# Delta-rule attention on one core: the Newton step on the triangular inverse becomes a Newton step on the solution in the scan, and the last doubling level builds one triangle only

**Trace summary.** How to read it: one execution, slowest core, us unless ns; L and a number is a source line. 1 busy time by engine, 2 the same in 40 slices (tenths; PEclk the granted TensorE clock), 3 DMA queues, 4 the chain that set the end, 5 groups by cost and what they waited for, 6 DMA issues and landing times. The chain is left out here.

```text
span 2674.1 us, 46789 instructions
## 1 busy us (share of the span) xinstructions
PE 2397.0 (90%) x16648; PEld 2224.0 (83%) x16648; DVE 1786.9 (67%) x3446; ACT 1123.2 (42%) x2316; POOL 756.6 (28%) x691
## 2 busy tenths in 40 slices
PE   6688999989889899988999989889998699989998
PEld 6688888888888888888888888888888588878887
DVE  5677777777777767776777787777777243544354
ACT  1334444544444444444445454444444233333333
POOL 7323333333333323232333333333233120202020
PEclk9889999999999999999999999999999899999999
DMA  5300000111001011100000111000000260211021
GB/s 173 127 17 25 25 25 25 53 49 41 25 29 41 25 41 49 48 25 25 25 25 29 48 49 48 36 26 25 25 9 9 113 233 32 95 61 66 32 95 48
DMA packets 56255, 133.14 MB, mean 50 GB/s; under 512 B 4320, under 2 KB 20704, under 8 KB 50400
## 3 DMA queue, kind: packets, MB, share of 16 engines
q1 hardware_dynamic: 56032, 130.17, 13.7%
HBM read 100.79 MB, written 29.36 MB: 49 GB/s over the span
## 5 line engine op out<-in xcount | busy, mean ns | idle before, releaser
L502 PE MATMUL ps_a<-xb,w_hi 128*128 128x256 f32 x3072 | 623.5, 294 | 43.4 <-ACT raw L769 25.8
L1080 DVE SCALAR_TENSOR_TENSOR conv<-raw,taps,conv 128x256 f32<-128x256 f32 x1152 | 616.0, 592 | 10.7
L502 PEld LDWEIGHTS ps_a<-xb,w_hi 128*128 128x128 f32 x3072 | 498.6, 196 | 57.0 <-ACT raw L769 31.1
L502 PE MATMUL ps_a<-xb,w_lo 128*128 128x256 f32 x1536 | 454.3, 296 | 0.0
L800 ACT ACTIVATE UW<-UU 128x512 fp32r<-128x512 f32 x192 | 123.6, 644 | 554.1 <-DVE UU L1115 342.1
L502 PEld LDWEIGHTS ps_a<-xb,w_lo 128*128 128x128 f32 x1536 | 300.5, 196 | 1.3
L557 PE MATMUL ps_inv<-TT,G 128*128 128x128 f32 x768 | 120.8, 283 | 106.0 <-DVE UU L1101 100.2
L557 PEld LDWEIGHTS ps_inv<-TT,G 128*128 128x128 f32 x768 | 108.9, 203 | 113.9 <-issue 105.8
L1471 DVE TENSOR_TENSOR f_hid<-f_g,f_psu 128x512 f32<-128x512 f32 x64 | 44.0, 687 | 235.8 <-PE f_psu L1363 216.6
L994 POOL TENSOR_TENSOR o_work<-o_raw 128x512 f32<-128x512 f32 x64 | 66.6, 1041 | 420.0 <-ACT o_raw L868 225.2
L1363 PE MATMUL f_psg<-f_x,f_guhi 128*128 128x512 f32 x512 | 160.5, 395 | 19.9 <-DMA f_x<-xT 13.1
(11 more groups left out here) (153 smaller groups left out, 6055.3 us busy)
## 6 DMA issues: line engine op xcount, KB each, us to landing
xb<-xT SPq DMA_DIRECT2D x32, 1024.0 KB, 5.5
part<-staged SPq DMA_DIRECT2D x64, 256.0 KB, 2.1
f_part<-part SPq DMA_DIRECT2D x16, 1024.0 KB, 5.5
w_in<-wqkv SPq DMA_DIRECT2D x24, 516.0 KB, 4.5
wf_sb<-wf SPq DMA_DIRECT2D x16, 768.0 KB, 19.5
f_x<-xT SPq DMA_DIRECT2D x12, 1024.0 KB, 6.7
n_x<-x SPq DMA_DIRECT2D x16, 256.0 KB, 5.7
xT<-n_hi SPq DMA_DIRECT2D x16, 256.0 KB, 2.3
```

What stands on the lines that cost most here:

```text
L502: last = mm(ps_a[u][:, t, :], weights[:, j, t, k, :], xb[c % 2][:, (0, 1, 0)[r], k, :], start=(k == 0 and r == 0), stop=(k == KT - 1 and r ...
L1080: nc.vector.scalar_tensor_tensor(sums, shifted, taps[:, j, t, i:i + 1], sums, ALU.mult, ALU.add)\
```

**Starting point.**

| what | value |
|---|---|
| time, median of 3 | 2678.37 us |
| the profiled execution: its time, its span | 2675.82 us, 2674.1 us |
| TensorE matmul busy | 2397.0 us, 90% |
| TensorE weight load busy | 2224.0 us, 83% |
| VectorE busy | 1786.9 us, 67% |
| ScalarE busy | 1123.2 us, 42% |
| GpSimd busy | 756.6 us, 28% |
| mean granted TensorE clock | 0.964 |

**Task.**

```python
def attn(x, Wq, Wk, Wv, Wb, Wo, conv_q, conv_k, conv_v, rms_w):     # B=2, S=1024, model 512, 16 heads of 128
    q, k, v = (causal_conv_silu(x @ W.T, conv) for W, conv in ...)   # conv of 4 taps
    beta = sigmoid(x @ Wb.T)
    q, k = l2norm(q) * 128 ** -0.5, l2norm(k)
    def step(state, inp):                                            # state: b, h, 128, 128
        qt, kt, vt, bt = inp
        delta = bt[..., None] * (vt - einsum('bhd,bhdv->bhv', kt, state))
        state = state + einsum('bhd,bhv->bhdv', kt, delta)
        return state, einsum('bhd,bhdv->bhv', qt, state)
    _, o = jax.lax.scan(step, 0, (qT, kT, vT, bT))
    o = o * rsqrt(mean(o * o, -1) + 1e-5) * rms_w
    return o.reshape(b, s, 2048) @ Wo.T
xn = layernorm(x)
out = x + attn(xn, ...) * silu(w_down(silu(xn @ w_gate.T) * (xn @ w_up.T)))   # hidden 2048
```

**Change tried.** The Newton step on the inverse is dropped, with its tiles and its operations on four engines. U of the last level, in F32R, is kept in two buffers and used in the scan directly: a first guess is U times the residual, rounded to F32R by ScalarE (rhs); then (I+M) times the guess in f32 (scan_back), the error by VectorE, U times the error, and the sum of both. GpSimd adds the identity to M, two buffers each. The last level no longer makes T. The levels start one hop later, at hop 3; the pairs are masked before M; both key products of the scan stand in hops 0 and 1; PROJECT and the tables of the convolution are dealt anew. The hops stay 17.

```diff
-RESIDUAL = 2 + 2 * NL
-HOPS = RESIDUAL + 3
-OWN_MM = 5
+FIRST_LEVEL = 3
+HOPS = FIRST_LEVEL + 2 * NL + 2
+OWN_MM = 2
-        ident_hi = sb("ident_hi", [P, P], F32R)
+        R = [Y[0], UW]
...
-        PROJECT = [8, 20, 4, 18, 2, 4, 12, 4, 4, 4, 14, 12, 0, 16, 12, 10, 0]
-        RAW = [3, 7, 10, 12, 15, 16]
-        CONV_A, CONV_B = [4, 8, 11, 13, 16, 17], [5, 9, 12, 14, 16, 18]
-        SILU = [6, 10, 13, 15, 17, 19]
+        PROJECT = [6, 6, 18, 18, 0, 0, 2, 14, 14, 0, 14, 18, 0, 20, 14, 0, 0]
+        RAW = [3, 4, 9, 12, 14, 15]
+        CONV_A, CONV_B = [3, 5, 9, 12, 14, 16], [4, 6, 10, 13, 15, 17]
+        SILU = [5, 7, 11, 14, 16, 18]
...
                 pe.wait_ge(y_done, NL * s + i + 1)
-                for h in range(HG):
-                    last = mm(ps_inv[1][:, h * P:(h + 1) * P], UW[:, h, :], y[:, h, :], start=True, stop=True)
-                last.then_inc(t_mm, 1)
+                if i < NL - 1:
+                    for h in range(HG):
+                        last = mm(ps_inv[1][:, h * P:(h + 1) * P], UW[:, h, :], y[:, h, :], start=True, stop=True)
+                    last.then_inc(t_mm, 1)
                 for h in range(HG):
                     last = mm(ps_inv[0][:, h * P:(h + 1) * P], y[:, h, :], UW[:, h, :], start=True, stop=True)
                 last.then_inc(u_mm, 1)
...
                 if x == 1:
 
-                    pe.wait_ge(state_done, 2 * r + 3)
+                    pe.wait_ge(resid_done, n)
                 elif not (isinstance(r, int) and r == 0):
...
-            def scan_upd(r, c, x):
-                u, n = c % 2, 2 * r + x
-                pe.wait_ge(u_ready[x], r + 1)
-                pe.wait_ge(resid_done, n + 1)
+            def scan_guess(r, c, x):
+                n = 2 * r + x
+                pe.wait_ge(u_done, NL * (r + 1))
+                pe.wait_ge(rhs_done, n + 1)
 
                 if x == 1:
                     pe.wait_ge(o_done, n)
                 elif not (isinstance(r, int) and r == 0):
                     pe.wait_ge(out_done, 2 * r)
                 for h in range(HG):
-                    last = mm(ps_s[1][:, h, :], U[u][x][:, h, :], resid[:, h, :], start=True, stop=True)
+                    last = mm(ps_s[1][:, h, :], u_of(c, x)[:, h, :], rhs[:, h, :], start=True, stop=True)
+                last.then_inc(guess_mm, 1)
+
+            def scan_back(r, c, x):
+                n = 2 * r + x
+                pe.wait_ge(m_done, n + 1)
+                pe.wait_ge(guess_done, n + 1)
+                if x == 0:
+                    pe.wait_ge(resid_done, n + 2)
+                else:
+                    pe.wait_ge(state_done, 2 * r + 3)
+                for h in range(HG):
+                    last = mm(ps_s[0][:, h, :], M[c % 2][x][:, h, :], upd[:, h, :], start=True, stop=True)
+                last.then_inc(back_mm, 1)
+
+            def scan_upd(r, c, x):
+                n = 2 * r + x
+                pe.wait_ge(error_done, n + 1)
+                for h in range(HG):
+                    last = mm(ps_s[1][:, h, :], u_of(c, x)[:, h, :], rhs[:, h, :], start=True, stop=True)
                 last.then_inc(upd_mm, 1)
 
                         values(s, c, hop // 6)
                     if INV and hop in (5, 6):
                         sum_squares(s, hop - 5)
-                    if SCAN and hop == 2:
-                        scan_upd(r, rc, 0)
-                    if SCAN and hop == 4:
-                        scan_state_out(r, rc, 0)
+                    if SCAN and hop == 1:
+                        scan_ks(r, rc, 1)
+                    if SCAN and hop in (2, 6):
+                        scan_guess(r, rc, hop // 6)
+                    if SCAN and hop in (3, 7):
+                        scan_back(r, rc, hop // 7)
+                    if SCAN and hop in (4, 8):
+                        scan_upd(r, rc, hop // 8)
+                    if SCAN and hop in (5, 9):
+                        scan_state_out(r, rc, hop // 9)
                     if INV and hop in (5, 9):
                         scores(s, c, hop // 9)
...
-            def copy_upd(r, x):
-                n = 2 * r + x
-                act.wait_ge(upd_mm, n + 1)
+            def copy_rhs(r, x):
+                n = 2 * r + x
+                act.wait_ge(resid_done, n + 1)
+                if not (isinstance(r, int) and n == 0):
+                    act.wait_ge(upd_mm, n)
+                nc.scalar.activation(rhs[:], resid[x][:], ACT.Copy).then_inc(rhs_done, 1)
+
+            def copy_guess(r, x):
+                n = 2 * r + x
+                act.wait_ge(guess_mm, n + 1)
                 if not (isinstance(r, int) and n == 0):
                     act.wait_ge(o_mm, n)
-                nc.scalar.activation(upd[:], ps_s[1][:], ACT.Copy).then_inc(upd_done, 1)
+                nc.scalar.activation(upd[:], ps_s[1][:], ACT.Copy).then_inc(guess_done, 1)
 
...
+
+            def add_ident(s, c, x):
+
+                pool.wait_ge(g_done, s + 1)
+                m = M[c % 2][x][:]
+                nc.gpsimd.tensor_tensor(m, m, all_heads(ident, P), ALU.add).then_inc(m_done, 1)
...
             def residual(r, c, x):
                 n = 2 * r + x
                 dve.wait_ge(ks_mm, n + 1)
-                if not (isinstance(r, int) and n == 0):
-                    dve.wait_ge(upd_mm, n)
+                if not (isinstance(r, int) and r == 0):
+                    dve.wait_ge(error_done, n - 1)
                 dve.wait_ge(v_done, n + 1)
-                tt(resid[:], v_nat[x][:], ps_s[0][:], ALU.subtract).then_inc(resid_done, 1)
+                tt(resid[x][:], v_nat[x][:], ps_s[0][:], ALU.subtract).then_inc(resid_done, 1)
+
+            def guess_error(r, c, x):
+                n = 2 * r + x
+                dve.wait_ge(rhs_done, n + 1)
+                dve.wait_ge(back_mm, n + 1)
+                tt(rhs[:], resid[x][:], ps_s[0][:], ALU.subtract).then_inc(error_done, 1)
+
+            def update(r, x):
+                n = 2 * r + x
+                dve.wait_ge(guess_done, n + 1)
+                dve.wait_ge(upd_mm, n + 1)
+                tt(upd[:], upd[:], ps_s[1][:], ALU.add).then_inc(upd_done, 1)
 
...
                     if INV and hop == 1:
                         for x in two:
-                            mask_m(s, x)
-                        for x in two:
                             mask_pairs(s, x)
                         for x in two:
-                            base(s, x)
-                    if INV and 2 <= hop < 2 + 2 * ON_ACT:
-                        (level_tu if hop % 2 else level_y)(s, (hop - 2) // 2)
-                    if INV and hop in (RESIDUAL, RESIDUAL + 1):
+                            mask_m(s, c, x)
                         for x in two:
-                            refine(s, c, x, hop)
-                    if SCAN and hop == 0:
-                        residual(r, rc, 0)
+                            base(s, c, x)
+                    if INV and FIRST_LEVEL <= hop < FIRST_LEVEL + 2 * ON_ACT:
+                        i, second = divmod(hop - FIRST_LEVEL, 2)
+                        if second:
+                            level_tu(s, c, i)
+                        else:
+                            level_y(s, i)
+                    if SCAN and hop in (0, 1):
+                        residual(r, rc, hop)
+                    if SCAN and hop in (3, 7):
+                        guess_error(r, rc, hop // 7)
+                    if SCAN and hop in (4, 8):
+                        update(r, hop // 8)
                     if INV and hop in (0, 6):
                         values(s, c, hop // 6)
                     if INV and hop == 7:
```

More of the change, by code:

```diff
@@ L293, in phase_attention @@
         pT = [sb(f"pT{x}", [P, HG, P]) for x in two]
-        M = [sb(f"M{x}", [P, HG, P]) for x in two]
+        M = [[sb(f"M{u}{x}", [P, HG, P]) for x in two] for u in two]
         G = sb("G", [P, HG, P], F32R)
         UW = sb("UW", [P, HG, P], F32R)
-        corr = [sb(f"corr{x}", [P, HG, P], F32R) for x in two]
         TT = sb("TT", [P, 2, HG, P], F32R)
-        UU = sb("UU", [P, 2, HG, P], F32R)
+        UU = [sb(f"UU{u}", [P, 2, HG, P], F32R) for u in two]
         Y = [sb(f"Y{u}", [P, HG, P], F32R) for u in range(1 + NL - ON_ACT)]
-        R = [sb(f"R{x}", [P, HG, P], F32R) for x in two]
-        U = [[sb(f"U{u}{x}", [P, HG, P]) for x in two] for u in two]
-        ident_hi = sb("ident_hi", [P, P], F32R)
+        R = [Y[0], UW]
         state = [sb(f"state{u}", [P, HG, P]) for u in two]
-        resid = sb("resid", [P, HG, P])
+        resid = [sb(f"resid{x}", [P, HG, P]) for x in two]
+        rhs = sb("rhs", [P, HG, P], F32R)
         upd = sb("upd", [P, HG, P])
@@ L332, in phase_attention @@
         stored = sem("a_stored")
-        consts, zeros, ident_done = sem("a_consts"), sem("a_zeros"), sem("a_ident_done")
+        consts, zeros = sem("a_consts"), sem("a_zeros")
         proj_mm, raw_done, conv_steps, silu_done = (sem(n) for n in (
@@ L345, in phase_attention @@
```

(157 more changed lines are left out.)

14 lines of the change are left out of this document (4 added, 10 removed).

**Forecast.** TensorE was taken as the bound, VectorE next. Saving 6.2 us of TensorE work and 3.1 of waiting, less 2 of new waits, gave about 7.2 us a step, 230 us over 32 steps: 2,450 us, range 2,390 to 2,545.

**After the run.** Change in run time: +1.2%.

The new kernel takes 2708.02 us (median of 5 runs, 2700.09 to 2722.61) against 2679.18 us before (2672.91 to 2683.46): a ratio of 1.0117, 95% interval 1.0082 to 1.0152. It is 1.2% slower; forecast were 2,450 us. The profiled execution has a span of 2720.9 us, and its mean granted clock is 0.929 where it was 0.964.

The account below looks back on a forecast made before the run.

Parts of the forecast that it names:

- 6.2 us a step less TensorE work: TensorE, per 29 steps: 296 us of products removed, 58.7 and 59 us added, balance 178 us less.
- 3.1 less waiting for the base of the inverse: TensorE before the inverse's first level: most of its 90.7 us wait in 29 times, 3.1 a step, would be covered.
- 2 for new waits: Longer scan (guess, back, error, update): new short waits where hops lack projection matmuls, allowed 2 us a step.
- 15% idle: VectorE keeps its 46 us a step and becomes the tighter neighbour; a step of 54 us leaves it 15% idle.
- The strongest way to be slower: Four extra hand-offs wait behind VectorE convolution halves: 11 us a step against 9 saved, about 2,740 us; slower 0.04.

**Why the prediction was wrong.**

**The main cause.** The change moved one short operation on VectorE from hop 14 to hop 15: the split of the second batch's turned output, which makes its low part (o_lo) for the output projection. There it stands behind a convolution half, and the half waits for a copy by ScalarE. So the output projection makes TensorE wait 4.2 us in a step (100.4 us in 24 steps), and most of the matmuls behind the wait run at 1.2 GHz. With this operation alone put back to hop 14 the new kernel took 2603.3 us instead of 2708.0, 2.85% faster than before instead of 1.2% slower. The kernel before with only this operation moved to hop 15 took 2796.7 us instead of 2679. The rest of the change is a gain; this placement costs more than the gain.

**Direction and size of the forecast.** 2,450 us was forecast and 2708.0 measured. The sum was 6.2 us a step less TensorE work, 3.1 less waiting for the base of the inverse, 2 for new waits. Of the 258 us between forecast and result the late split accounts for 105 (2708.0 less 2603.3). The scaling of k, which stood behind the same convolution half, accounts for 21 more (2603.3 less 2581.8 with both moved). Most of the other 132 is the balance of TensorE's work: it came out 3.9 us a step smaller than forecast, some 123 us in 32 steps.

**The step that failed first: new waits of 2 us, in the scan.** I looked for new waits where the code is new (guess, back, error, update) and allowed 2 us a step. Those hand-offs cost next to nothing: in 1,800 us the only one with a wait on another engine is the update, 0.5 us; in the code projections or other products stand between them. The levels of the inverse took the allowance, 2.2 us a step in 29 steps: 38.4 us for VectorE's T, one of the two triangles, where it had been 3.2, and 24.7 for G, GpSimd's sum of the two M tiles. On top of that comes the great wait, 4.2 us a step, and it sits in an operation whose text did not change, only its hop. The lists of hops tell it: that of the split went from 10 and 14 to 11 and 15 on VectorE, and the turning matmuls went from 9 and 13 to 10 and 14; the output products stayed in 12 and 15. The distance from the second split to its reader went from one hop to none. The table of projections left less to cover it, too: 28 of their matmuls stood between the second turning and the output products, and 14 do now; no run here deals them anew. I read no tables of hops for that.

**VectorE "15% idle".** I judged VectorE by its busy share. It was 71% busy in the new kernel's steps (1,089.55 of 1,525.5 us), less than before, and still the one that TensorE waited for: it idled 1.83 us in front of a convolution half with the needed operation standing behind that half. What counted was the order of its queue.

**The clock was taken as given.** The sum priced all that stays at its old duration. But the granted clock fell from 0.97 to 0.92 in the same steps. In the step whose timeline was read, the wait of 4.2 us was followed by about 3.6 us at half the clock: the twelve products of the output, 0.23 us apart at full clock, started up to 0.43 us apart. With the wait gone the spacing was 0.23 again and the clock 0.95, so most of the fall followed the wait. Not all of it did: by these clocks (an estimate) some 10 us of a step ran at 1.2 GHz where it had been 4 before the change, and still 6 with the split put back. In that last kernel the lower clock also came without a long wait right before it (window, us, busy time of TensorE, its weight loads, VectorE, ScalarE and GpSimd, then the granted clock):

```profile
1322.00:1329.30 7.30, 7.03 (x60) 6.89 (x61) 6.16 (x12) 3.29 (x7) 3.25 (x3) 1.00 0.01 2
1329.30:1332.70 3.40, 3.40 (x19) 3.40 (x18) 0.95 (x3) 0.00 (x0) 0.00 (x0) 0.50 0.00 0
```

TensorE was busy for 7.03 of 7.30 us and then had 3.4 us at half the clock. So a thinner stream of matmuls is not ruled out for the rest; no run here settles it.

**The balance of TensorE, 6.2 us a step, was too large even so.** With the late split and the late scaling of k both mended, busy time fell from 56.18 to 53.83 us a step: 2.35. One term was mis-sized by reading: busy time divided by the count was taken for what one matmul occupies, and that does not hold for groups that alternate. The pair of products that formed the refined inverse did, and each was counted over the other's time. The timeline of the kernel before gives their pace:

```profile
1230.60 0.22 PE L589 MATMUL ps_inv<-ident_hi,TT 128*128 128x128 f32 x1
...
1230.66 0.27 PE L590 MATMUL ps_inv<-corr,R 128*128 128x128 f32 x1
...
1232.22 0.28 PE L590 MATMUL ps_inv<-corr,R 128*128 128x128 f32 x1
```

Sixteen of them take 1.9 us, and not the 3.6 that their two busy times (52.2 and 53.3 us in 29 steps) give. The Trainium skill, page "Perfetto Trace Analysis", "Identifying the Most-Contended Engine", says that matmul busy time is not a good measure of how close a kernel is to roofline, since matmuls are pipelined. For the price of a group the trace shows it too large here, by a factor of 1.9 for that pair. The three new products took 2.5 and 2.4 us a step, 4.9 together, where 4.1 had been priced. By these two corrections the balance is 3.6, 1.2 more than measured. Some 0.8 of that (an estimate) is the old update product: its matmuls had a mean of 336 ns where the residual product of the same shape had 280, since part of them ran at the lower clock behind the wait for the base, and at the residual product's price its 84.3 us would be about 60. The lower clock did not leave with it: with split and scaling both mended the new product with I+M, of the same shape, had a mean of 322 ns. The rest is not settled.

**What was right, in part.** The wait for the base, 90.7 us in 29 times, went to 4.4 us, as forecast, but waits for G and T took most of its place. In front of the same product, before and after, in 1,800 us:

```profile
L557 PE MATMUL ps_inv<-TT,G 128*128 128x128 f32 x696 | 109.0, 282 | 96.1 <-DVE UU L1101 90.7 <-DVE TT L1115 3.2 <-ACT TT L827 2.2
L549 PE MATMUL ps_inv<-TT,G 128*128 128x128 f32 x684 | 114.0, 293 | 70.6 <-DVE TT L1103 38.4 <-POOL G L940 24.7 <-DVE UU L1090 4.4
```

That is 0.9 us a step less, not 3.1. TensorE was the busiest engine, but less the bound than I thought: leaving out the correction of the scan took 2.4 us of busy time out of a step and shortened it by 1.0.

**The strongest way to be slower** was named as hand-offs of the scan behind convolution halves. That a convolution half on VectorE would be in the way was right; what stood behind it was the output's split, not the scan's error or update. The end of the phase is a small exception: its last two steps took 109.2 us after 91.7. They took 95.0 without the correction, 95.9 with the early split, 102.8 with the scaling of k early as well, and 98.5 in the old kernel with its split late, so I can't part the two there.

**What to carry to other kernels.**

When a change moves pieces between hops, list for each engine the distance from producer to reader before and after, also for pieces whose code is the same, and look at what stands ahead of the producer in its engine's own order and what that waits for. Here a wait of 4.2 us on TensorE cost its length and then some 3.6 us at half the clock, so look for both. Price removed matmuls by the distance of their starts in the timeline, not by the busy time of a group, and expect less than that where other engines close the loop.

**What the runs showed of the hardware.**

GpSimd's sum G of two f32 tiles took 1.8 times as long in the new order. The group in the window of 300 to 2100 us, after and before:

```profile
L940 POOL TENSOR_TENSOR G<-M 128x512 fp32r<-128x512 f32 x29 | 67.5, 2327 | 405.5 <-DVE M L1079 405.5
```

```profile
L958 POOL TENSOR_TENSOR G<-M 128x512 fp32r<-128x512 f32 x29 | 37.1, 1279 | 146.4 <-DVE M L1093 146.4
```

The operation is the same, 2327 ns against 1279. In the new order VectorE makes the base, four operations with both inputs in SBUF, right behind M, at the time when GpSimd adds; before, the two masks of the pairs, which read PSUM, stood in between. The Trainium skill, page "SBUF — State Buffer", "SBUF: two separate sides", says that VectorE and GpSimd share a pair of ports that one of them holds for a whole instruction. The 2327 ns agree with it; no run here moves the base away from G to prove it.
